# Cross-attention on one core: the sixteen-column copy of the maxes as a tensor_scalar, and two orders of work retouched

## The chip, the core and the metric

The kernel runs on one core of a Trainium2 chip. The core has five engines that run side by side: TensorE (PE, matmuls; PEld is its weight load), VectorE (DVE), ScalarE (ACT), GpSimd (POOL) and SyncE (SP, which here only issues DMAs). The metric is the device time of one execution in microseconds (us), lower is better.

## The reference

For each of 32 batch items, `x` and `ctx` are 512 tokens of 512 features; there are 16 heads of 32 features.

```python
qn  = layer_norm(q, q_norm_g, q_norm_b)        # q  = x
kvn = layer_norm(kv, kv_norm_g, kv_norm_b)     # kv = ctx
Q, K, V = heads(qn @ Wq), heads(kvn @ Wk), heads(kvn @ Wv)
scores = einsum('bhqd,bhkd->bhqk', Q, K) / sqrt(32)
attn = softmax(scores, axis=-1)
ctx = merge(einsum('bhqk,bhkd->bhqd', attn, V))
out = q + gelu(ctx @ Wo + bo)
```

All of it is in fp32, and products are made of a high and a low part (three partial products per 128-row tile).

## The kernel before, in words

The work of one batch item is cut into four **steps** (0 to 3), one for each group of four heads (a unit). The loop over batch items is unrolled for the first two and the last two passes and is a hardware loop in between; there is a prologue pass, numbered -1, and an epilogue pass. In each step every engine works through a list written out by hand (`ORDER`, lines 47 to 81), one string for each step. A token such as `st*2` means two items of that kind. Engines run their lists in order and meet only through semaphores, so an instruction that waits holds up everything behind it on its own engine.

The kinds that matter here, with their lines:

- PE: `q`, `k`, `v`, `o` are parts of projection products (L649), `x` transposes normalised tokens (L717), `st` makes transposed scores for the softmax (L665), `s` makes the scores a second time for the row maxima (L673), `pv` multiplies probabilities by V (L683), `z` sums the denominators (L692), and `m`, the last PE item of each step, transposes the row maxima of the next unit (L733). `m` waits for `max_copied`, the semaphore that DVE's `md` raises.
- DVE: `s` reduces each 128x512 score tile to one column of `maxes` (L563); it takes 16 of them per unit. `md` (L612) then copies those 16 columns, 96 to 111, into columns 112 to 127 of the same tile. `q`, `k`, `x` (L548, L546) make low parts out of PSUM. `ln`, `la`, `lv` (L582, L587/L588, L593/L594) are the layer-norm statistics of the next batch item. `zt`, `zr`, `zb`, `cn` normalise the context, and `ml` (L618) builds `max_hl` after `m`.
- ACT: `st` is the exponential (L453), `k` evacuates the K projection with its bias into `k_nat` (L487), `mh` and `mx` (L492, L496) turn the transposed maxima into the extra rows of `q_stack` that the first `st` of the next unit needs.
- POOL: `add` (L390) adds pairs of probability tiles, 128x1024 elements out of two SBUF operands, six for each unit; `ln` (L403, L406) makes the reciprocal deviation, `split` (L414) and `res_add` (L411) work on 128x512.

The chain around the change is therefore: last `s` on PE, its reduction on DVE, `md` on DVE, `m` on PE, `mh` on ACT, `ml` on DVE, four `mx` on ACT, first `st` of the next step on PE. PE runs on with the projection parts that stand behind `m` in its list.

```python
if kind == "m" and valid(b1):
    bank = gen_bank(pe, b, "m", u1)
    wait(pe, max_copied, t1 + 1)
    pe.matmul(bank[:, 0:P],
              maxes[:, u1 % 2, :], ident[:], start=True, stop=True,
              is_transpose=True).then_inc(full["m"], 1)
```

Of the kernel before, what the change touches and what calls it, by code (L numbers as in the profile page):

```python
# [5 lines left out]
ALU = mybir.AluOpType  # L6
ACT = mybir.ActivationFunctionType
AX_X = mybir.AxisListType.X
# [4 lines left out]
P = 128  # L13
# [8 lines left out]
SROW = KROWS  # L22
SHIFTS = P - SROW
# [38 lines left out]
    ),  # L62
    "dve": (
# [72 lines left out]
def build(nc, x, ctx_in, q_g, q_b, kv_g, kv_b, wq, wk, wv, wo, bo, out):  # L136
    B = x.shape[0]
    with ExitStack() as es:
        def sb(name, shape, dt=F32):
            return es.enter_context(nc.sbuf_tensor(name, shape, dt))  # L140
# [4 lines left out]
        def sem(name):  # L145
            return es.enter_context(nc.semaphore(name))
# [20 lines left out]
        maxes = sb("maxes", [P, 2, P])  # L167
# [34 lines left out]
        max_copied = sem("max_copied")  # L202
# [47 lines left out]
        def valid(b):  # L250
            return not known(b) or 0 <= b < B

        def wait(eng, s, value):

            assert known(value) or value.min_val > 0
            if not known(value) or value > 0:
                eng.wait_ge(s, value)

        def unit(b, s, off):

            return b + (s + off) // NU, (s + off) % NU
# [242 lines left out]
        def _(dve):  # L504
# [46 lines left out]
            def batch(b):  # L551
                for s in range(NU):
                    b1, u1 = unit(b, s, 1)
# [3 lines left out]
                    for kind, n, part in PLAN["dve"][s]:  # L557
# [25 lines left out]
                        if kind == "la" and valid(b + 1):  # L583
                            k = 8 * (b + 1) + n
# [4 lines left out]
                        if kind == "lv" and valid(b + 1):  # L589
                            k = 8 * (b + 1) + n  # L590
# [18 lines left out]
                                     bias_k[:, u2:u2 + 1])  # L609
                        if kind == "md" and valid(b1):  # L610
                            wait(dve, max_done, 16 * (t1 + 1))
                            dve.tensor_reduce(maxes[:, u1 % 2, SROW + SHIFTS // 2:P],  # L612
                                              maxes[:, u1 % 2, SROW:SROW + SHIFTS // 2].unsqueeze(2), AX_X,
                                              ALU.max).then_inc(max_copied, 1)
                        if kind == "ml" and valid(b1):
                            wait(dve, max_cut_done, t1 + 1)
                            wait(dve, shift_rows, NC * t1)
# [2 lines left out]
                                                     op0=ALU.mult, op1=ALU.add).then_inc(free["m"], 1)  # L620

            all_batches(dve, batch)


# [135 lines left out]
```

## Time and profile before

| what | value |
|---|---|
| median of 3 runs | 3656.94 us (3651.13 to 3658.27) |
| the profiled execution | 3656.94 us |
| its span, first to last instruction | 3654.7 us |
| mean granted TensorE clock | 0.985 |
| PE busy | 3485.3 us (95%) |
| DVE, ACT, POOL busy | 2237.8, 2340.2, 2315.8 us (61 to 64%) |
| one pass of four steps in the loop | about 109.66 us |

An engine's busy time is the time in which its instructions ran; the span is the time from the first to the last instruction, and what the execution adds to it is 2.2 us. In the rows below an arrow names what ended an engine's idle time.

### The profile page before, as it was taken

The page shows a single profiled execution, that of the slowest core. Times are in us where ns is not written, and L with a number is a line of the kernel's source. Part 1 is how long each engine was busy: PE and PEld are TensorE (multiplying, and loading weights), DVE is VectorE, ACT ScalarE, POOL GpSimd, SP SyncE. Part 2 cuts the span into 40 slices and gives each one's busy share as a digit, 9 for nine tenths or more (in the row PEclk, how much of TensorE's full clock was granted, in tenths as well). Part 3 has the DMA queues.
Part 4 walks back from the last instruction along what each step waited for, and adds up shares of the span by engine and source line. Part 5 has one row for each costly group of instructions (what it writes and reads, how often), then busy time and mean ns, then how long its engine had stood idle before and what let it go on. Part 6 is the DMA issues. An engine that isn't in the chain of part 4 may idle for free.

```text
span 3654.7 us, 60710 instructions
## 1 busy us (share of the span) xinstructions
PE 3485.3 (95%) x16744; PEld 2151.8 (59%) x16744; DVE 2237.8 (61%) x4647; ACT 2340.2 (64%) x3983; POOL 2315.8 (63%) x1552
## 2 busy tenths in 40 slices
PE   5999999999999999999999999999999999999996
PEld 4565556665556665556665556665556665556662
DVE  4665666666666666666666666666566666666652
ACT  2566667666667666666666666666666666666653
POOL 0366666666666666666666666666666766666755
PEclk8899999999999999999999999999999999999998
DMA  3456556556556556556556556556656555646542
GB/s 87 75 93 110 92 85 98 95 92 110 94 81 99 98 92 108 95 80 99 99 92 106 97 78 100 101 92 103 101 75 99 99 96 98 105 72 101 99 76 49
DMA packets 189022, 340.18 MB, mean 93 GB/s; under 512 B 23105, under 2 KB 23105, under 8 KB 188994
## 3 DMA queue, kind: packets, MB, share of 16 engines
q1 hardware_dynamic: 186880, 339.83, 56.0%
q10 hardware_dynamic: 2114, 0.01, 0.0%
q8 instruction: 13, 0.21, 0.0%
q14 instruction: 15, 0.12, 0.0%
HBM read 104.87 MB, written 33.55 MB: 38 GB/s over the span
## 4 chain that ended last, share of the span: by engine, by line
PE 86%; DVE 6%; issue 4%; ACT 3%; DMA 1%; POOL 0%; SPq 0%; ACTq 0%; POOLq 0%; DVEq 0%
PE gen L649 36%; PE score L673 15%; PE score L665 13%; PE ctx L683 13%; DVE maxes L563 4%; PE gen L692 3%; PE gen L717 3%; ACT q_stack L496 2%; DVE cT L546 1%; PE gen L711 1%; PE gen L733 1%; ACT probs L453 1%; PE score L633 1%; ACT ctx_hl L459 0%; DMA ctx_n<-in_L_xattn_bo 0%
## 5 line engine op out<-in xcount | busy, mean ns | idle before, releaser
L390 POOL TENSOR_TENSOR probs<-probs 128x1024 f32<-128x1024 f32 x768 | 1811.1, 2383 | 746.7 <-PE ctx L683 741.5
L563 DVE TENSOR_REDUCE maxes<-score 128x1 f32<-128x512 f32 x2048 | 1341.0, 682 | 458.1 <-PE score L673 447.4
L453 ACT ACTIVATE probs<-score 128x512 f32<-128x512 f32 x2048 | 1131.8, 597 | 395.5 <-PE score L665 388.0
L673 PE MATMUL score<-k_stack,q_stack 96*128 96x512 f32 x2048 | 840.3, 441 | 49.1 <-DVE maxes L563 32.9
L665 PE MATMUL score<-q_stack,k_stack 128*128 128x512 f32 x2048 | 769.6, 418 | 21.0 <-ACT q_stack L496 16.0
L673 PEld LDWEIGHTS score<-k_stack,q_stack 96*128 96x128 f32 x2048 | 378.2, 188 | 495.6 <-DVE maxes L563 356.0
L683 PE MATMUL ctx<-probs,v_sb 128*32 128x512 f32 x4096 | 543.2, 609 | 0.0
L665 PEld LDWEIGHTS score<-q_stack,k_stack 128*128 128x128 f32 x2048 | 376.3, 189 | 261.5 <-ACT probs L453 142.6
L649 PE MATMUL gen<-w_v,cT 128*128 128x512 f32 x1536 | 412.5, 397 | 11.7 <-DVE k_nat L548 6.2
L649 PE MATMUL gen<-w_o,ctx_hl 128*128 128x512 f32 x1536 | 411.9, 397 | 5.3 <-POOL ctx_hl L414 4.6
L403 POOL TENSOR_TENSOR rstd<-var_eps,minus_half 128x1 f32<-128x1 f32 x256 | 140.2, 547 | 422.2 <-DVE neg_mean L594 422.2
L649 PE MATMUL gen<-xT,w_q 128*128 128x512 f32 x1536 | 404.4, 396 | 0.9 <-DVE max_hl L618 0.8
L649 PE MATMUL gen<-cT,w_k 128*128 128x512 f32 x1536 | 401.6, 398 | 0.2 <-ACT act_out L468 0.2
L548 DVE SCALAR_TENSOR_TENSOR q_nat<-gen,bias_q,q_nat 128x512 fp32r<-128x512 f32 x128 | 95.9, 749 | 490.4 <-ACT q_nat L482 490.4
L496 ACT ACTIVATE q_stack<-max_hl,chunk_mask 32x512 fp32r<-32x512 f32 x512 | 326.3, 706 | 35.2 <-DVE max_hl L618 33.6
L649 PEld LDWEIGHTS gen<-w_v,cT 128*128 128x128 f32 x1536 | 288.9, 190 | 75.0 <-issue 10.9
L649 PEld LDWEIGHTS gen<-w_o,ctx_hl 128*128 128x128 f32 x1536 | 287.1, 190 | 77.5 <-issue 9.6
L649 PEld LDWEIGHTS gen<-cT,w_k 128*128 128x128 f32 x1536 | 292.7, 192 | 62.2 <-ACT act_out L468 0.6
L649 PEld LDWEIGHTS gen<-xT,w_q 128*128 128x128 f32 x1536 | 288.7, 190 | 66.7 <-DVE max_hl L618 8.4
L492 ACT ACTIVATE max_cut<-gen,cut_sign 32x128 fp32r<-32x128 f32 x128 | 46.0, 359 | 330.3 <-PE gen L733 330.3
L464 ACT ACTIVATE v_sb<-gen 128x512 f32<-128x512 f32 x128 | 76.5, 597 | 253.1 <-PE gen L649 252.3
L411 POOL TENSOR_TENSOR res<-res,act_out 128x512 f32<-128x512 f32 x128 | 164.3, 1284 | 108.4 <-ACT act_out L468 105.4
(73 smaller groups left out, 2764.2 us busy)
## 6 DMA issues: line engine op xcount, KB each, us to landing
k_stack<-k_nat SPq DMA_DIRECT2D x384, 256.0 KB, 9.8
q_stack<-q_nat SPq DMA_DIRECT2D x384, 256.0 KB, 6.1
tok<-in_x SPq DMA_DIRECT2D x128, 256.0 KB, 10.7
tok<-in_ctx SPq DMA_DIRECT2D x128, 256.0 KB, 11.2
res<-in_x SPq DMA_DIRECT2D x128, 256.0 KB, 7.2
out<-res SPq DMA_DIRECT2D x128, 256.0 KB, 2.3
probs<-in_L_xattn_Wo SPq DMA_DIRECT2D x1, 1024.0 KB, 5.8
probs<-in_L_xattn_Wq SPq DMA_DIRECT2D x1, 1024.0 KB, 8.8
```

The lines of the kernel that those rows point to most:

```text
L390: pool.tensor_tensor(probs[:, c + 1, heads], probs[:, c + 1, heads], probs[:, c, heads], ALU.add).then_inc(pool_added, 1)
L403: pool.tensor_tensor(rstd[:, n:n + 1], var_eps[:, n:n + 1], minus_half[:], ALU.pow).then_inc(ln_rstd, 1)
L411: pool.tensor_tensor(res[:, n % 2], res[:, n % 2], act_out[:], ALU.add).then_inc(act_out_free, 1)
L453: act.activation(probs[:, n, part, :], score[i % 2][:], ACT.Exp, scale=SCALE).then_inc(exp_done, 1)
L496: act.activation(q_stack[SROW:P, u1 % 2, :, P * n:P * (n + 1)], raw(max_hl[SROW:P, :]).unsqueeze(1).to_broadcast([SHIFTS, HU, P]), ACT.Ide ...
L563: dve.tensor_reduce(maxes[:, u1 % 2, SROW + i:SROW + i + 1], score[2 + i % 2][:], AX_X, ALU.max, negate=True).then_inc(max_done, 1)
L649: mm = pe.matmul(bank[:, :], stationary(hs, c), moving(hm, c), start=(part == 0 and c == 0), stop=(closed and part == PARTS - 1 and c == N ...
L665: pe.matmul(score[i % 2][:, :], k_stack[:, s % 2, part, P * n:P * (n + 1)], q_stack[:, s % 2, part, :], start=True, stop=True).then_inc(st ...
L673: pe.matmul(score[2 + i % 2][:, :], q_stack[0:KROWS, u1 % 2, n, P * part:P * (part + 1)], k_stack[0:KROWS, u1 % 2, n, :], start=True, stop ...
L683: mm = pe.matmul(ctx_ps[s % 2][DH * j:DH * (j + 1), :], v_sb[:, n, lo:lo + DH], probs[:, n, j, :], start=(n == 0), stop=(n == NC - 1))
L692: mm = pe.matmul(bank[DH * j:DH * (j + 1), :], ones[:], probs[:, 3, j, :], start=True, stop=True)
L717: mm = pe.matmul(bank[:, P * c:P * (c + 1)], tok[:, n, P * c:P * (c + 1)], ident[:], start=True, stop=True, is_transpose=True)
```

## The change

Two of the hand-written lists are altered. In ACT's list of step 3, `k` moves from behind the first `st` to ahead of it. In DVE's list of step 0, `lv1`, `lv2`, `la3` and `ln4` each move one `s` earlier and `la2` one `s` later. And the copy `md` is written as a `tensor_scalar` that multiplies by 1.0 in place of a `tensor_reduce` by maximum over an axis of length one. Data, operands and semaphores stay as they are.

```diff
@@ ORDER["act"], step 3
-        "st k st*7 q st*6 v st*2 v mh split mx*4",
+        "k st*8 q st*6 v st*2 v mh split mx*4",
@@ ORDER["dve"], step 0
-        "q ln la k zt s zr zb lv cn ln*2 s la*2 s ln s*2 lv s lv la s ln s*3 lv s*6 md ln ml la",
+        "q ln la k zt s zr zb lv cn ln*2 s la s la ln s lv s lv la s ln s*4 lv s*6 md ln ml la",
@@ VectorE, kind "md"
                             wait(dve, max_done, 16 * (t1 + 1))
-                            dve.tensor_reduce(maxes[:, u1 % 2, SROW + SHIFTS // 2:P],
-                                              maxes[:, u1 % 2, SROW:SROW + SHIFTS // 2].unsqueeze(2), AX_X,
-                                              ALU.max).then_inc(max_copied, 1)
+                            dve.tensor_scalar(maxes[:, u1 % 2, SROW + SHIFTS // 2:P],
+                                              maxes[:, u1 % 2, SROW:SROW + SHIFTS // 2], 1.0, None,
+                                              ALU.mult).then_inc(max_copied, 1)
```

## Rows read from the trace of the kernel before

**Rows 1.** The page: busy time of each engine, share of the span, instructions.
```profile
PE 3485.3 (95%) x16744; PEld 2151.8 (59%) x16744; DVE 2237.8 (61%) x4647; ACT 2340.2 (64%) x3983; POOL 2315.8 (63%) x1552
```

**Rows 2.** Groups by line: busy us, mean ns | idle before, releaser.
```profile
L612 DVE TENSOR_REDUCE maxes<-maxes 128x16 f32<-128x16 f32 x128 | 21.4, 167 | 3.3
L594 DVE TENSOR_SCALAR neg_mean<-moments 128x1 f32<-128x1 f32 x256 | 35.8, 143 | 0.0
L534 DVE TENSOR_SCALAR probs<-probs,norm_cols 128x512 f32<-128x512 f32 x12 | 5.0, 479 | 0.0
...
L571 DVE RECIPROCAL z_inv<-ctx_n 128x16 f32<-128x16 f32 x128 | 31.1, 243 | 1.2
```

**Rows 3.** Timeline, end of step 2, pass 15 (start us, us).
```profile
1839.06 2.38 POOL L390 TENSOR_TENSOR probs<-probs 128x1024 f32<-128x1024 f32 x1
1839.70 0.17 DVE L612 TENSOR_REDUCE maxes<-maxes 128x16 f32<-128x16 f32 x1
1840.01 0.30 PE L733 MATMUL gen<-ident,maxes 128*128 128x128 f32 x1
```

**Rows 4.** Timeline, end of step 3, pass 15.
```profile
1865.21 2.39 POOL L390 TENSOR_TENSOR probs<-probs 128x1024 f32<-128x1024 f32 x1
1865.34 0.17 DVE L612 TENSOR_REDUCE maxes<-maxes 128x16 f32<-128x16 f32 x1
```

**Rows 5.** Timeline, end of step 1, pass 15.
```profile
1814.04 2.37 POOL L390 TENSOR_TENSOR probs<-probs 128x1024 f32<-128x1024 f32 x1
1815.77 0.16 DVE L612 TENSOR_REDUCE maxes<-maxes 128x16 f32<-128x16 f32 x1
1815.84 0.68 DVE L546 TENSOR_TENSOR cT<-gen,cT 128x512 fp32r<-128x512 f32 x1
1816.07 0.30 PE L733 MATMUL gen<-ident,maxes 128*128 128x128 f32 x1 [0.55 <-DVE maxes L612]
1816.65 0.65 PE L717 MATMUL gen<-ident,tok 128*128 128x128 f32 x4 [0.28 <-DVE cT L546]
```

**Rows 6.** Timeline, end of step 0, pass 15.
```profile
1788.76 0.17 DVE L612 TENSOR_REDUCE maxes<-maxes 128x16 f32<-128x16 f32 x1
1788.83 2.40 POOL L390 TENSOR_TENSOR probs<-probs 128x1024 f32<-128x1024 f32 x1 [0.24 <-PE ctx L683]
1789.42 0.33 PE L733 MATMUL gen<-ident,maxes 128*128 128x128 f32 x1
```

**Rows 7.** POOL's first work after its set-up, in the timeline.
```profile
50.50 0.56 POOL L403 TENSOR_TENSOR rstd<-var_eps,minus_half 128x1 f32<-128x1 f32 x1 [46.81 <-DVE neg_mean L594]
```

**Rows 8.** ACT at the start of step 3, pass 15.
```profile
1844.37 0.60 ACT L453 ACTIVATE probs<-score 128x512 f32<-128x512 f32 x1 [0.59 <-PE score L665]
1844.99 0.69 ACT L487 ACTIVATE k_nat<-gen,bias_k 128x512 fp32r<-128x512 f32 x1
```

**Rows 9.** DVE in step 0 of pass 15, and PE's weight loads there.
```profile
1776.56 0.68 DVE L563 TENSOR_REDUCE maxes<-score 128x1 f32<-128x512 f32 x1
1777.16 0.14 DVE L593 TENSOR_SCALAR var_eps<-moments 128x1 f32<-128x1 f32 x1
...
1777.25 0.42 PEld L673 LDWEIGHTS score<-k_stack,q_stack 96*128 96x128 f32 x2
```

**Rows 10.** Start of `md` at the end of step 3 in passes 6, 7 and 8.
```profile
875.89 0.17 DVE L612 TENSOR_REDUCE maxes<-maxes 128x16 f32<-128x16 f32 x1
986.83 0.17 DVE L612 TENSOR_REDUCE maxes<-maxes 128x16 f32<-128x16 f32 x1
1096.48 0.17 DVE L612 TENSOR_REDUCE maxes<-maxes 128x16 f32<-128x16 f32 x1
```

**Rows 11.** Stretches: us, busy of each engine, granted clock (PEclk), DMA share, GB/s.
```profile
956.17:959.58 3.41, 2.57 (x14) 1.02 (x13) 3.04 (x6) 0.00 (x0) 3.41 (x3) 1.00 1.11 137
959.58:963.00 3.42, 3.42 (x15) 1.98 (x8) 0.85 (x3) 1.43 (x3) 3.42 (x3) 0.50 1.06 125
```

**Rows 12.** POOL's unbroken run of work around the end of step 1, pass 15.
```profile
1811.71 9.39 POOL L390 TENSOR_TENSOR probs<-probs 128x1024 f32<-128x1024 f32 x4
```

## The prediction

> **What bounds the kernel now.** I read the page first: PE is busy for 95% of the span [rows 1], so only time that PE loses can move the result. Then the groups by line, for what the edited instructions take [rows 2]: the copy `md` runs 128 times at 167 ns. Then the timeline at the end of each of the four steps, where `md` and the PE transpose `m` behind it meet. The loop repeats itself almost exactly, so one pass stands for all.
>
> At the end of step 2, `md` starts at 1839.70 and `m` at 1840.01, 0.31 us later [rows 3], of which `md` itself is 0.17; PE has nothing else to do in between, since `m` is next in its list. In step 3 `md` starts at 1865.34 [rows 4] and PE again stands in front of `m`. In step 1 `md` starts at 1815.77 and `m` at 1816.07, a start that the trace puts down to `md`; behind `md` on DVE stands the low part of `x6`, at 1815.84, and PE's `x7` at 1816.65 waits for that one [rows 5]. In step 0 `md` is over at 1788.93 and `m` starts only at 1789.42, so there is 0.49 us of cover [rows 6].
>
> The reader is to see one more thing in these rows: what POOL does while `md` runs. In steps 1, 2 and 3 it is in the middle of a probability `add` out of SBUF, from 1814.04 to 1816.41 [rows 5], from 1839.06 to 1841.44 [rows 3] and from 1865.21 to 1867.60 [rows 4]. In step 0 its `add` starts at 1788.83, 0.07 us after `md` [rows 6]. Today this overlap costs `md` nothing: it takes 0.16 to 0.17 us in all four places [rows 3 to 6].
>
> **The copy, by its own duration.** A `tensor_scalar` took 143 ns for one column and 479 ns for 512 columns [rows 2], which is 0.66 ns a column, so 16 columns come to about 153 ns against 167: 14 ns less. It would count where `m` waits for it alone, in 32 + 32 ends of steps 2 and 3: 0.9 us. In step 1 it is the start of `x6` that decides, which comes 0.07 us after `md`'s start in any case; in step 0 the 0.49 us cover it. Bounds: no shorter than the one-column 143 ns, a gain of 24 ns or 1.5 us in all; no longer than the 243 ns of a reciprocal on the same 128x16 in SBUF [rows 2], a loss of 76 ns, 4.9 us in 64 places and, if `x6` moves as much, 2.4 us in step 1.
>
> **The copy, beside POOL.** The new `md` is another kind of instruction: a one-source elementwise operation from SBUF to SBUF with many columns. The only ones of that kind in the trace are the twelve of 128x512 in the set-up, which cost 0.66 ns a column [rows 2], and they ran before POOL had any work: it did nothing for 46.81 us before 50.50 [rows 7]. That rate says that DVE moves more than the plain stream for them, and the path that it takes for this may be one that POOL needs too. No row shows such an operation beside a running `add`. So the wait of `md` lies between nothing and the rest of the `add` that is running, and I take the rest of the `add`: 0.64 us in step 1 (1816.41 - 1815.77), 1.74 us in step 2 (1841.44 - 1839.70), 2.26 us in step 3 (1867.60 - 1865.34), nothing in step 0, where `md` comes first and is over in 0.17 us. A clean overlap is shown only for the old form, whose rate is not that of the twelve, so it is not the nearer row.
>
> The Trainium skill says this outright: "SBUF — State Buffer", section "Who interferes with whom", has `tensor_scalar` in a two-port mode contend with GpSimd, the one that comes second blocking fully until the other's instruction is over, while a `tensor_reduce` on trn2 never contends; "VectorE: DVE Perf Modes", section "Mode 2×_2P", gives fp32 `tensor_scalar` that mode from SBUF to SBUF when the outermost dimension is even, and 16 is. The 479 ns of the 128x512 form agree with the mode; no row here shows the blocking.
>
> What queues behind a late `md`: on DVE `x6` in step 1, the context product `cn` in step 3, `ml` everywhere; on PE everything, since `m` is next in a list that is worked in order; and after `m` the chain `mh`, `ml`, `mx` starts late by as much, with the first `st` of the next step at its end. Nothing catches up, so each wait passes through whole: 32 x 0.64 = 20.5, 32 x 1.74 = 55.7, and 31 x 2.26 = 70.1 (the `md` of the prologue has no `add` beside it). Together 146.3 us.
>
> **The clock.** In pass 7 PE was busy for 2.57 of 3.41 us while its granted clock stood at 2.4 GHz, and in the next 3.42 us the clock was 0.50 of that, 1.2 GHz [rows 11]. From one end of step 3 to the next that pass took 110.94 us, the following one 109.65 [rows 10], so a fall costs 1.28 us. It happens in six passes of the loop, each time at the end of step 2, where PE waits most. Two stalls of about 2 us in each pass will make this common. I take one fall for each of the stalls in steps 2 and 3 and none for the 0.64 us: 2 x 1.28 x 31 = 79.4 us. Bounds: none, and three in a pass, 119 us.
>
> **The orders.** ACT is idle for 0.59 us before the first exponential of step 3, and `k`, 0.69 us long, follows that exponential at 1844.99 [rows 8]. In front it fills the idle time and delays the first exponential by at most 0.10 us; the `st` on PE that reuses its bank stands behind another projection part, which hides that, and the second exponential no longer has `k` ahead of it. I take nothing, with 31 x 0.10 = 3.1 us as the bound either way. On DVE the reduction at 1776.56 gets `lv2` and `la3` in front and loses `lv1`, about 0.13 us later, so it ends near 1777.37; the `s` on PE that needs it is the second of the two whose weights load from 1777.25 on, near 1777.48 [rows 9]. That is cover of 0.11 us, and nothing is paid; without it 0.13 x 31 = 4 us. Neither order passes a DMA.
>
> **The sum.** The profiled execution took 3656.94 us, its span 3654.7 with 2.2 us around it, and it is itself the median of the runs. 3656.9 + 146.3 + 79.4 - 0.9 = 3881.7 us, about 3882.
>
> **The rivals.**
> - *The copy runs beside POOL unhindered* (not slower). For it: DVE and POOL overlap everywhere in this trace without a mark on either. Against it: none of that overlap has this kind of instruction. It decides at the first `md` of step 2: if it takes 0.15 us beside a running `add`, nothing is lost. Then 3656.9 - 0.9 = 3656 us; the bounds above make it 3652 (-1.5 and -3.1) to 3671 (+4.9, +2.4, +3.1 and +4).
> - *The wait is there and also in step 0.* `md` leads the `add` by only 0.07 us [rows 6]; if it asks second, it waits until 1791.23, `m` follows 0.31 later at 1791.54 in place of 1789.42: 2.12 x 32 = 67.8 us more, 3950 us, and up to 41 more for the clock.
> - *POOL keeps its way through its whole run of work.* Its adds follow each other with no gap, four of them up to 1821.10 around the end of step 1 [rows 12]. `md` would then wait 5.33 us there, 170 us over the passes, and as its runs behind the ends of steps 2 and 3 are as long or longer, at least three times that: above 4160 us.
> - *The wait is there, and the clock is not touched*: 3656.9 + 146.3 - 0.9 = 3802 us. This is the lower end of the forecast's own case.
>
> **Chances.** The forecast's case, waits in steps 1 to 3 with none to three falls a pass, 0.70 (3802 to 3921); step 0 as well 0.12; POOL's whole run 0.05; no wait 0.13. The range 3785 to 3985 holds nearly all of the first and most of the second. A difference of 0.2% (7 us) is about what can be told from none here. Without the wait the time stays within 0.2% with 0.10, is faster with 0.02, slower with 0.01; with it, it is slower: in all 0.88 slower.
>
> **What would show it.** In the profile after: the mean of L612's new form well above 0.5 us in place of 0.167, in three kinds (near 0.8, 1.9 and 2.4 us) and one near 0.15; `m` waiting for it in steps 1 to 3; the passes near 117 us; the mean clock below 0.985. Each `add` of POOL unchanged at 2.38 us. The prediction is wrong if `md` stays near 0.15 us, if a wait ends before the `add` does, or if PE makes up for `m` by the first `st`.

## The result, and the profile after

The changed kernel takes 3850.75 us in the median (3848.27 to 3868.14), the kernel before 3656.85 beside it: a ratio of 1.0543, with a 95% interval from 1.0514 to 1.0571. The profiled execution took 3845.27 us, 188.3 more than that of before.

The groups by line of the changed kernel, the copy `md` first, then POOL's adds and the transpose `m` (busy us, mean ns | idle before, releaser):

```profile
L612 DVE TENSOR_SCALAR maxes<-maxes 128x16 f32<-128x16 f32 x128 | 153.0, 1196 | 3.3
L390 POOL TENSOR_TENSOR probs<-probs 128x1024 f32<-128x1024 f32 x768 | 1807.2, 2378 | 804.5 <-PE ctx L683 800.3 <-issue 1.4
L733 PE MATMUL gen<-ident,maxes 128*128 128x128 f32 x128 | 40.5, 316 | 153.9 <-DVE maxes L612 153.9
```

The copy is seven times as long as before [rows 2], and PE now idles 153.9 us ahead of `m`, all of it put down to the copy. The timeline at the four ends of a step in pass 15 (start us, us) shows what the copy does in that time. Step 0, to be read against [rows 6]:

```profile
1870.92 0.17 DVE L612 TENSOR_SCALAR maxes<-maxes 128x16 f32<-128x16 f32 x1
1871.00 2.40 POOL L390 TENSOR_TENSOR probs<-probs 128x1024 f32<-128x1024 f32 x1 [0.24 <-PE ctx L683]
1871.58 0.33 PE L733 MATMUL gen<-ident,maxes 128*128 128x128 f32 x1
```

Step 1, against [rows 5]:

```profile
1896.20 2.36 POOL L390 TENSOR_TENSOR probs<-probs 128x1024 f32<-128x1024 f32 x1
1897.92 0.68 DVE L612 TENSOR_SCALAR maxes<-maxes 128x16 f32<-128x16 f32 x1
1898.74 0.30 PE L733 MATMUL gen<-ident,maxes 128*128 128x128 f32 x1 [1.07 <-DVE maxes L612]
```

Steps 2 and 3, against [rows 3, 4]:

```profile
1922.38 2.34 POOL L390 TENSOR_TENSOR probs<-probs 128x1024 f32<-128x1024 f32 x1
1923.02 1.74 DVE L612 TENSOR_SCALAR maxes<-maxes 128x16 f32<-128x16 f32 x1
1924.91 0.30 PE L733 MATMUL gen<-ident,maxes 128*128 128x128 f32 x1 [1.65 <-DVE maxes L612]
...
1950.06 2.33 POOL L390 TENSOR_TENSOR probs<-probs 128x1024 f32<-128x1024 f32 x1
1950.19 2.24 DVE L612 TENSOR_SCALAR maxes<-maxes 128x16 f32<-128x16 f32 x1
1952.57 0.30 PE L733 MATMUL gen<-ident,maxes 128*128 128x128 f32 x1 [2.15 <-DVE maxes L612]
```

Each time the copy ends about 0.04 us behind the add it met: 1898.60 after 1898.56, 1924.76 after 1924.72, 1952.43 after 1952.39. In step 0 it comes 0.08 us ahead of the add and takes 0.17. From the copy's start to `m` it is now 0.82, 1.89 and 2.38 us in steps 1, 2 and 3, where it was 0.30, 0.31 and 0.31 (in step 3 from 1865.34 [rows 4] to this line of the kernel before):

```profile
1865.65 0.30 PE L733 MATMUL gen<-ident,maxes 128*128 128x128 f32 x1
```

That makes `m` late by 0.52, 1.58 and 2.07 us, and over the passes 32 x 0.52 + 32 x 1.58 + 31 x 2.07 = 131 us.

That not every instruction of VectorE waits, nor every `tensor_scalar`, is in the same trace. Here two one-column `tensor_scalar`s run in the middle of an add that goes on until 1865.26, and take 0.14 us:

```profile
1862.87 2.39 POOL L390 TENSOR_TENSOR probs<-probs 128x1024 f32<-128x1024 f32 x1
...
1864.33 0.14 DVE L593 TENSOR_SCALAR var_eps<-moments 128x1 f32<-128x1 f32 x1
1864.39 0.14 DVE L594 TENSOR_SCALAR neg_mean<-moments 128x1 f32<-128x1 f32 x1
```

The other 57 us are what is left of the 188.3. They are put down to TensorE's clock, which comes to 0.963 in the mean after 0.985. Four stretches (us, busy of PE, PEld, DVE, ACT, POOL, granted clock, DMA share, GB/s): around the late `m` of step 3 and behind it, and the same for step 1.

```profile
1952.00:1953.80 1.80, 1.04 (x4) 0.80 (x5) 1.38 (x3) 0.86 (x2) 1.80 (x2) 1.00 1.08 132
1953.80:1957.20 3.40, 3.40 (x9) 2.65 (x9) 0.00 (x0) 2.67 (x5) 3.40 (x3) 0.50 1.08 129
...
1895.80:1899.20 3.40, 2.06 (x12) 0.48 (x10) 3.39 (x6) 0.93 (x3) 3.40 (x3) 1.00 1.07 126
1899.20:1902.60 3.40, 3.28 (x10) 2.81 (x11) 1.74 (x3) 2.35 (x5) 3.40 (x2) 0.50 1.07 126
```

The granted clock is at its lower level, 1.2 GHz, in 3.4 us near the start of step 0 and again near that of step 2, each time after PE had idled. From the `m` of step 3 in pass 14 to that of step 0 in pass 15 it is 35.07 us in the changed kernel:

```profile
1836.51 0.30 PE L733 MATMUL gen<-ident,maxes 128*128 128x128 f32 x1 [2.16 <-DVE maxes L612]
```

(to 1871.58 above), and 33.39 in the kernel before:

```profile
1756.03 0.30 PE L733 MATMUL gen<-ident,maxes 128*128 128x128 f32 x1
```

(to 1789.42 [rows 6]). No stall lies in between, so the fall costs 1.68 us there. By the trace's record of the clock it comes in every pass but the first at the start of step 0 (31 x 1.68 = 52 us), and in 19 of them at the start of step 2. What it costs there shows between the `m` of step 1 and that of step 2: 26.17 us in pass 15 with it (1898.74 to 1924.91 above), and 25.54 us in pass 17 without:

```profile
2130.89 0.30 PE L733 MATMUL gen<-ident,maxes 128*128 128x128 f32 x1 [1.08 <-DVE maxes L612]
2156.43 0.30 PE L733 MATMUL gen<-ident,maxes 128*128 128x128 f32 x1 [1.67 <-DVE maxes L612]
```

Over all passes the difference is 0.7 us in the median, 13 us in 19 passes. At the start of step 3 it comes in six passes, as often as in the kernel before, and costs 1.2 us each time (28.85 us from `m` to `m` in place of 27.69). The counted falls make 72 us, less the 8 us of the six in the kernel before: 64. The remainder of 57 lies below that in part because the set-up happened to be shorter in this execution: the first `m` starts at 104.6 us after 108.5, and it lies anywhere from 104.3 to 110.1 in the other profiles.

### The profile page after: what moved, and what is told of

The parts are those of the page before. It is cut to its first block, busy times and chain, and to the rows that moved or that the text cites. A ratio compares the mean times of both kernels' runs of the same rounds, so it can differ in the third digit from the quotient of the medians.

```text
span 3843.2 us, 60710 instructions
## 1 busy us (share of the span) xinstructions
PE 3548.0 (92%) x16744; PEld 2208.3 (57%) x16744; DVE 2366.4 (62%) x4647; ACT 2342.7 (61%) x3983; POOL 2312.2 (60%) x1552
## 4 chain that ended last, share of the span: by engine, by line
PE 80%; DVE 10%; issue 5%; POOL 2%; ACT 1%; DMA 1%; SPq 0%; POOLq 0%; ACTq 0%; DVEq 0%
PE gen L649 36%; PE score L673 14%; PE score L665 12%; PE ctx L683 10%; DVE maxes L563 5%; DVE maxes L612 4%; PE gen L692 3%; PE gen L717 2%; POOL probs L390 1%; DVE cT L546 1%; PE gen L733 1%; PE gen L711 1%; ACT q_stack L496 1%; PE score L633 1%; POOL rstd L403 0%
## 5 line engine op out<-in xcount | busy, mean ns | idle before, releaser
L390 POOL TENSOR_TENSOR probs<-probs 128x1024 f32<-128x1024 f32 x768 | 1807.2, 2378 | 804.5 <-PE ctx L683 800.3
L649 PE MATMUL gen<-w_v,cT 128*128 128x512 f32 x1536 | 458.8, 434 | 11.7 <-DVE k_nat L548 6.2
L649 PE MATMUL gen<-xT,w_q 128*128 128x512 f32 x1536 | 425.1, 411 | 0.9 <-DVE max_hl L618 0.8
L649 PEld LDWEIGHTS gen<-w_v,cT 128*128 128x128 f32 x1536 | 320.2, 211 | 86.7 <-issue 11.0
L649 PEld LDWEIGHTS gen<-xT,w_q 128*128 128x128 f32 x1536 | 306.5, 202 | 69.7 <-DVE max_hl L618 4.2
```

What stands on the lines that cost most here:

```text
L390: pool.tensor_tensor(probs[:, c + 1, heads], probs[:, c + 1, heads], probs[:, c, heads], ALU.add).then_inc(pool_added, 1)
L649: mm = pe.matmul(bank[:, :], stationary(hs, c), moving(hm, c), start=(part == 0 and c == 0), stop=(closed and part == PARTS - 1 and c == N ...
```

## The experiments

**The parts of the change.** First the copy alone, in the kernel before.

```diff
-                            dve.tensor_reduce(maxes[:, u1 % 2, SROW + SHIFTS // 2:P],
-                                              maxes[:, u1 % 2, SROW:SROW + SHIFTS // 2].unsqueeze(2), AX_X,
-                                              ALU.max).then_inc(max_copied, 1)
+                            dve.tensor_scalar(maxes[:, u1 % 2, SROW + SHIFTS // 2:P],
+                                              maxes[:, u1 % 2, SROW:SROW + SHIFTS // 2], 1.0, None,
+                                              ALU.mult).then_inc(max_copied, 1)
```

> The kernel before with one edit: the copy of the sixteen columns as a tensor_scalar; both orders as before. Theory A (the copy waits on VectorE for GpSimd's running add, and TensorE waits behind it): the whole loss, 3840 to 3855 us, with copies of 0.68, 1.75, 2.25 us at the ends of steps 1, 2, 3 and 0.17 in step 0. Rival B (the orders are what costs): 3650 to 3660 us, the copy short.

Measured: 3853.03 us (3842.41 to 3868.67), ratio 1.052 (1.0504 to 1.0536). Its copies (minimum, median, maximum in ns, first and last start in us):

```profile
L612 DVE TENSOR_SCALAR maxes<-maxes x128: 174/688/6853, 104.1 to 3804.4; 128x16 f32<-128x16 f32 x128
```

In the median they took 0.67, 1.75 and 2.25 us at the ends of steps 1, 2 and 3 and 0.17 in step 0, as expected; six of step 3 took far longer, which comes further down. Then the two orders alone, with the old copy.

```diff
-        "st k st*7 q st*6 v st*2 v mh split mx*4",
+        "k st*8 q st*6 v st*2 v mh split mx*4",
...
-        "q ln la k zt s zr zb lv cn ln*2 s la*2 s ln s*2 lv s lv la s ln s*3 lv s*6 md ln ml la",
+        "q ln la k zt s zr zb lv cn ln*2 s la s la ln s lv s lv la s ln s*4 lv s*6 md ln ml la",
```

> The kernel before with the two orders of the change and the old tensor_reduce copy. Theory A: within 3650 to 3660 us, at most 3 us from the kernel before. Rival B: 3800 us or more.

Measured: 3655.52 us beside 3659.64, ratio 0.999 (0.9981 to 0.9999). The copy is the whole loss, and the orders are worth nothing or a few us. Rival B has fallen.

**Another form: two inputs out of SBUF.**

```diff
-                            dve.tensor_reduce(maxes[:, u1 % 2, SROW + SHIFTS // 2:P],
-                                              maxes[:, u1 % 2, SROW:SROW + SHIFTS // 2].unsqueeze(2), AX_X,
-                                              ALU.max).then_inc(max_copied, 1)
+                            dve.tensor_tensor(maxes[:, u1 % 2, SROW + SHIFTS // 2:P],
+                                              maxes[:, u1 % 2, SROW:SROW + SHIFTS // 2],
+                                              maxes[:, u1 % 2, SROW:SROW + SHIFTS // 2],
+                                              ALU.max).then_inc(max_copied, 1)
```

> The kernel before with the copy as a tensor_tensor that takes the maximum of the sixteen columns with themselves: two inputs out of SBUF, one element at a time. Theory A1 (what the copy waits for is a second way of VectorE into SBUF, which GpSimd holds during an add; any form with a second stream needs it): as slow as the changed kernel, 3840 to 3860 us. Rival A2 (only the fast two-at-a-time streaming of a tensor_scalar is held up): 3652 to 3662 us, the copy about 0.17 us.

Measured: 3846.89 us (3834.97 to 3892.29), ratio 1.0502 (1.0477 to 1.0527). Its copy in the groups by line:

```profile
L612 DVE TENSOR_TENSOR maxes<-maxes 128x16 f32<-128x16 f32 x128 | 199.1, 1555 | 3.3
```

The medians at the ends of the steps are those of the `tensor_scalar`, 0.68, 1.75 and 2.25 us; the mean is higher because ten copies of step 3 in this profile are of the far longer kind. So it is not the multiplication, nor the fast streaming of one input as such; an instruction with two SBUF inputs is held up in the same way. The Trainium skill, "SBUF — State Buffer", section "Who interferes with whom", names just these two kinds, a 2-port mode and two SBUF inputs against a GpSimd instruction that reads SBUF; the runs agree in that both wait, 1.2 us and 1.6 us in the mean for a copy that takes 0.17 where no add runs.

**Is it the running add?** POOL's adds were cut to 32 of each head's 512 columns, once with the old copy and once with the new one. What is left out is most of the sum for the softmax denominators.

```diff
-                pool.tensor_tensor(probs[:, c + 1, heads], probs[:, c + 1, heads], probs[:, c, heads],
-                                   ALU.add).then_inc(pool_added, 1)
+                pool.tensor_tensor(probs[:, c + 1, heads, 0:D // 16], probs[:, c + 1, heads, 0:D // 16],
+                                   probs[:, c, heads, 0:D // 16], ALU.add).then_inc(pool_added, 1)
```

> The kernel before, with GpSimd adding only the first 32 of each head's 512 columns of the probabilities (the denominators of the other columns are left short, so part of the computation is left out); tensor_reduce copy. It is the base for the next kernel. All theories: 3635 to 3660 us, the copy 0.17 us everywhere.

Measured: 3647.8 us, ratio 0.9975 (0.9966 to 0.9984).

> The same with the tensor_scalar copy: the same form as in the changed kernel, and hardly any running add to meet. Theory A (the copy waits for the add that is running): within 15 us of the kernel with the small adds and the tensor_reduce copy. Rival E (the new form is slow in this place whatever GpSimd does): 3830 us or more.

Measured: 3651.9 us, ratio 0.9988 (0.9979 to 0.9998), 4.1 us above the one with the old copy. The 128 copies, by their line (minimum, median, maximum in ns):

```profile
L612 DVE TENSOR_SCALAR maxes<-maxes x128: 174/175/295, 104.6 to 3598.3; 128x16 f32<-128x16 f32 x128
```

The same instruction at the same place takes 0.175 us when there is no long add to meet. Rival E has fallen. The 0.29 us stands at the ends of step 1: there the copy asks 0.06 us after one of the short adds, of 0.32 us, has begun, and ends 0.03 us behind it. So it waits for a short add too.

**How long does it wait?** Each add was written as two of half the length, with the new copy.

```diff
-                pool.tensor_tensor(probs[:, c + 1, heads], probs[:, c + 1, heads], probs[:, c, heads],
-                                   ALU.add).then_inc(pool_added, 1)
+                for h in (HU // 2 * half, HU // 2 * half + 1):
+                    done = pool.tensor_tensor(probs[:, c + 1, h], probs[:, c + 1, h], probs[:, c, h], ALU.add)
+                done.then_inc(pool_added, 1)
```

> The change's copy with the orders of before, and every add of GpSimd written as two of 128x512, half as long each. Theory A (the copy waits for the end of the one instruction that is running, not for the end of the work): waits under 1.3 us each, counted along GpSimd's run of work about 0.95, 0.82 and 0.20 us at the ends of steps 1, 2 and 3, so some 49 us of stall over the passes and fewer falls of the clock: 3695 to 3750 us. Rival K (the way is kept as long as GpSimd has work in its queue): 3840 us or more.

Measured: 3745.42 us (3744.91 to 3754.4), ratio 1.0249 (1.0233 to 1.0265).

```profile
L613 DVE TENSOR_SCALAR maxes<-maxes x128: 174/654/1275, 108.2 to 3681.4; 128x16 f32<-128x16 f32 x128
L391 POOL TENSOR_TENSOR probs<-probs 128x512 f32<-128x512 f32 x1536 | 1920.5, 1284 | 741.8 <-PE ctx L684 734.7 <-issue 2.1
```

No copy takes longer than 1.275 us, the length of one half add, though POOL had more of them in line. The medians at the ends of steps 1, 2 and 3 are 1.26, 0.94 and 0.37 us, somewhat more than the counting gave, and every one of these copies ends 0.03 to 0.04 us behind the half add that it met. `m` is late by 1.10, 0.77 and 0.20 us, 66 us over the passes in place of 131, and the loss is 89.5 us in place of 194. That is what waiting for one instruction would do, and Rival K has fallen for this kernel.

**Is the late `m` all of it?** The next kernel has the old copy and nothing that contends. In front of the copy stands another `tensor_reduce` of a constant tile, long enough to make `m` late by the same amounts.

```diff
+                            if s > 0 and not (known(b) and b < 0):
+                                dve.tensor_reduce(delayed[:, s:s + 1], raw(w_hl["o"][:, 0]).rearrange(
+                                    "p c n -> p (c n)")[:, 0:(0, 422, 1450, 1939)[s]], AX_X, ALU.max)
                             dve.tensor_reduce(maxes[:, u1 % 2, SROW + SHIFTS // 2:P],
```

> The kernel before with its tensor_reduce copy, and in front of it in steps 1, 2 and 3 another tensor_reduce over 422, 1450 and 1939 columns of a constant weight tile, long enough to delay the copy by 0.51, 1.58 and 2.09 us: the delays that the transpose of the maxes shows in the changed kernel. Nothing contends. Theory A (the loss is the late start of that transpose with what TensorE's clock makes of it, nothing else): 3835 to 3860 us, and the same falls of the clock. Rival D (GpSimd or others lose time too, by the contention itself): clearly less than the changed kernel, below 3825 us.

Measured: 3847.5 us (3846.77 to 3855.18), ratio 1.052 (1.0504 to 1.0536), 3 us from the changed kernel (188 us above the kernel before it, the changed one 194), and PE waits for the copy ahead of `m` as long as it does there (154.3 against 153.9 us):

```profile
L737 PE MATMUL gen<-ident,maxes 128*128 128x128 f32 x128 | 41.1, 321 | 154.3 <-DVE maxes L616 154.3
```

So the lateness of `m`, with what the clock makes of it, is the loss; nothing is lost on the side that is larger than the intervals of the two ratios, some 10 us. The expectation that the clock falls in the same way was not met: in passes 1 to 30 there are 46 and not 54, 30 behind step 3 in both, but 4 behind step 1 and 12 behind step 2 where the changed kernel has 18 and 6. The costs of the two mixtures come out within a few us of each other.

**Where the clock's part comes from.** The stand-in at one step at a time; the diff is that of the kernel before with `s == 1`, `s == 2` or `s == 3` in place of `s > 0`.

> The stand-in reduction (422 columns, 0.51 us) at the end of step 1 alone, old copy. If the delay alone counts: 32 x 0.51 = 16 us, 3673 us. If a short stall there also makes the clock fall at the start of step 2 in two passes of three, as the changed kernel shows, at about 0.66 us a fall: 3673 + 13 = 3686 us. If, as the prediction had it, a stall this short leaves the clock alone: 3673.

Measured: 3683.74 us beside 3659.89, ratio 1.0066 (1.005 to 1.0081): 23.9 us, of which 16 are the delay.

> The stand-in reduction (1450 columns, 1.58 us) at the end of step 2 alone, old copy. The delay alone: 32 x 1.58 = 51 us, 3707 us. With a fall of the clock in every pass at 1.28 us, as the prediction had it: 3747 us. With falls as rare as the changed kernel shows at the start of step 3 (six passes, no more than before the change): 3707 us.

Measured: 3745.0 us, ratio 1.0228 (1.0213 to 1.0244): 85.1 us, of which 51 are the delay and 34 the clock's.

> The stand-in reduction (1939 columns, 2.09 us) at the end of step 3 alone, old copy. The delay alone: 31 x 2.09 = 65 us, 3721 us. With a fall in every pass at 1.28 us: 3761 us; at the 1.65 us by which step 0 is longer in the changed kernel: 3772 us.

Measured: 3753.34 us, ratio 1.0258 (1.024 to 1.0275): 93.5 us, of which 65 are the delay and 28 the clock's.

By the trace's record there are 14, 30 and 22 falls in passes 1 to 30 for one stall, 46 for the three, and 6 in the kernel before. A stall at step 2 alone brings a fall in every pass, as the prediction had it, but in the changed kernel there are six. A short stall at step 1 does touch the clock, which the prediction had denied, but not as the expectation of that run had it: only 2 of its 14 falls stand behind the stall, and the other 12 at the end of step 2, where the kernel before has its six. That its time was met at 3684 us is luck. The three stalls alone add up to 202 us and together cost 188, so the cost of a stall depends on the others. In the changed kernel all six falls behind step 2 come in passes that have none behind step 1; why the clock falls after one stall and not after another stays open.

**Waits of a second kind.** In the profiles with the copy alone and with the two inputs, 6 and 10 of the 31 copies at the end of step 3 took 6.85 us and not 2.25. One of them, its add run of POOL (the copy asks 0.11 us after the second of the four began) and its `m`:

```profile
789.06 6.85 DVE L612 TENSOR_SCALAR maxes<-maxes 128x16 f32<-128x16 f32 x1
...
786.60 9.28 POOL L390 TENSOR_TENSOR probs<-probs 128x1024 f32<-128x1024 f32 x4
...
796.06 0.45 PE L733 MATMUL gen<-ident,maxes 128*128 128x128 f32 x1 [6.77 <-DVE maxes L612]
```

The copy let three adds pass and ended at 795.91, behind the last one's 795.88. No further add follows there, nor after any other of these copies, so the runs do not tell whether such a copy waits for three adds or for the end of GpSimd's whole run. All sixteen had asked 0.107 to 0.108 us after the start of their add. An attempt to move the question away from there, with the new copy:

```diff
+                            if s == NU - 1:
+                                dve.memset(delayed[:, 0:1], 0.0)
                             dve.tensor_scalar(maxes[:, u1 % 2, SROW + SHIFTS // 2:P],
```

> The kernel with the tensor_scalar copy alone, and in step 3 a memset of one column on VectorE right ahead of the copy, so that it asks about 0.06 us later. Theory L (the copy's waits of 6.85 us through three adds come only when it asks 0.107 to 0.108 us after an add began, as in all sixteen of them so far): it now asks 0.16 to 0.21 us after, no wait is longer than 2.3 us, and the runs lie close together at 3838 to 3852 us. Rival M (the long waits come at random whenever the copy asks early in an add): some stay, and single runs reach 3860 us and more.

Measured: 3858.89 us (3855.76 to 3868.08), ratio 1.0548 (1.0533 to 1.0564). Its copies:

```profile
L615 DVE TENSOR_SCALAR maxes<-maxes x128: 170/693/6860, 105.6 to 3795.2; 128x16 f32<-128x16 f32 x128
```

The memset moved most copies by some 0.02 us and not 0.06, and five copies of step 3 still took 6.86 us; these had asked 0.100 to 0.101 us after the add began, the other 26 at 0.137 and later or, once, at 0.058. Theory L has fallen as it was put. All 21 long waits seen lie between 0.100 and 0.108 us, but nine short ones lie there too, eight of them in the profile of the changed kernel (0.102 to 0.106). What decides in that band stays open, and the kernel with the half adds does not test it, as none of its copies asked there. A long wait costs 4.6 us: the profiled execution with six of them took 3868.67 us, 27.6 less is 3841, and its other runs went down to 3842.41.

**A version without the copy.** TensorE can make the doubled rows by itself. The copy is taken out of VectorE's work, which the diff leaves out here:

```diff
-                            wait(pe, max_copied, t1 + 1)
-                            pe.matmul(bank[:, 0:P],
-                                      maxes[:, u1 % 2, :], ident[:], start=True, stop=True,
-                                      is_transpose=True).then_inc(full["m"], 1)
+                            wait(pe, max_done, 16 * (t1 + 1))
+                            for n2, first in enumerate((SROW, SROW - SHIFTS // 2)):
+                                mm = pe.matmul(bank[SROW:P, 0:P], maxes[:, u1 % 2, first:first + SHIFTS], ident[:],
+                                               start=(n2 == 0), stop=(n2 == 1))
+                            mm.then_inc(full["m"], 1)
```

> No copy at all: TensorE makes the doubled rows itself, with two products of 32 stationary columns (96 to 127 and 80 to 111 of the maxes, of which 80 to 95 and 112 to 127 are zero) accumulated into rows 96 to 127, in place of one transpose. Theory A: what waits for the copy in the kernel before (0.31 us from its start to the transpose) shrinks by up to 0.15 us in steps 2 and 3 and 0.07 in step 1, 31 x 0.37 = 11 us: about 3645 us. Against it: two products may take longer than one transpose, and the chain to the next step's first scores with them; with 0.3 us more in three steps, 3670 us.

Measured: 3674.47 us beside 3655.94, ratio 1.0044 (1.003 to 1.0058). The end of a step 2 in its timeline:

```profile
1846.44 0.60 PE L729 MATMUL gen<-ident,maxes 128*32 128x128 f32 x4
...
1847.08 0.36 ACT L492 ACTIVATE max_cut<-gen,cut_sign 32x128 fp32r<-32x128 f32 x1 [6.29 <-PE gen L729]
```

`m` starts at once, but two fp32 products are four matmuls of 0.60 us together where the transpose took 0.30 [rows 3], so `mh`, which the next step's first scores hang on, does not start earlier. The products keep PE busy for 82.9 us in all, the transposes for 40.3, and the record of the clock has 12 falls in passes 1 to 30 in place of 6; how the 18.5 us are shared between the two was not measured. Of all versions that compute the whole result, the one with the orders alone is the fastest, by 0.1%.

## Why the prediction was right, and where it was off

- **The copy waits for the running add: right, in its place and its end.** Predicted waits 0.64, 1.74 and 2.26 us and none in step 0; the copies took 0.68, 1.74, 2.24 and 0.17 us in pass 15. The doubt about step 0, where only 0.07 us decide, did not come true in any of 32 passes. It does not hold for every copy: in the profiles of three other kernels with a copy that waits, 5 to 10 of the 31 copies of step 3 waited for three adds.
- **"Each wait passes through whole": nearly.** What passes through is the wait less the 0.17 us that the copy took before in any case, since it ends 0.04 us behind the add and does not start there. That term was 146.3 us and measured 131. For the same reason the durations named as signs, 0.8, 1.9 and 2.4 us, are each some 0.15 too long. The stand-in shows that nothing catches up.
- **The copy by its own duration: the sign was wrong, the size without effect.** 153 ns were worked out from the slope between 1 and 512 columns; it is 174 ns where nothing runs beside it, 7 more than the `tensor_reduce`. The term was 0.9 us of gain.
- **The clock: right in kind, off in place and size.** Two falls a pass at 1.28 us, behind steps 2 and 3, made 79.4 us. What is left beside the delays is 57 us, and the falls counted in the trace come to 64. There is one in every pass behind step 3, at 1.68 us and not 1.28; behind step 2 there are only six, as before the change; and 19 stand behind the 0.52 us stall of step 1, for which the prediction had taken none. So one of the two places was right, and that the sum came as near as it did is partly luck.
- **The orders: nothing, as predicted** (0.999, interval 0.9981 to 0.9999).
- **The sum**: 3882 predicted, 3850.75 measured in the median and 3845.27 in the profiled execution. The terms of the wait and of the clock were 15 and 22 us too large, and 0.9 us had been taken off for a gain that did not come: together the 36 us to the latter. As the 57 us are a remainder, that this adds up confirms nothing.
- **The rivals.** "Runs beside POOL unhindered" is refuted by the timeline. "POOL keeps its way through its whole run of work" was put as all or nothing; something like it happens to single copies of step 3 in some executions, which wait until the last add of the run is over. "The wait is there, and the clock is not touched", 3802 us, is refuted by the measured time and by the 54 falls in passes 1 to 30.

The page of the profile moved as said in the prediction in most points: the mean of L612 is 1.2 us, the passes take 116.1 us (117 were predicted), and the clock is lower. "Each add unchanged at 2.38 us" holds in the mean (2378 ns).

## What to carry to other kernels

Before an instruction of VectorE changes its form, look at what GpSimd does at that moment, not only at the duration of the instruction. A `tensor_scalar` over sixteen columns from SBUF to SBUF, and a `tensor_tensor` with two SBUF inputs, waited here for the end of GpSimd's running add, which itself has two SBUF inputs; other GpSimd instructions were not tried. A `tensor_reduce` over an axis of length one is a copy that did not wait, and shorter GpSimd instructions shortened the wait. And a stall of TensorE is to be priced with its clock: here 57 us came on top of 131, and the falls stood behind the longest stall and the shortest, hardly behind the middle one.

## What the runs showed of the hardware that was not expected

- A copy that asks 0.100 to 0.108 us after the start of an add is sometimes passed over until the last of the adds that follow back to back is done, 6.85 us in place of 2.25, in up to 10 of 31 passes; others that ask in the same band are not.
- With sixteen columns the `tensor_scalar` is not faster than the `tensor_reduce`: 174 ns against 167, though it takes 0.66 ns a column between 1 and 512 columns.
- A one-column `tensor_scalar` takes 0.14 us in the middle of an add, where one over sixteen columns waits for the end of it.
- With a stall of 0.51 us at the end of step 1 alone there are more falls of the clock (14 in passes 1 to 30 against 6), 12 of them a whole step later. The same stalls in company cost less than their sum (188 us against 202).
